# A two-layer graph network on eight cores: layer-norm statistics of three batches moved from VectorE to ScalarE, with a gated warm-up and new orders

## The chip, the cores and the metric

The kernel runs on all 8 NeuronCores of one Trainium2 chip. Each core handles 4 of the 32 batches, with the whole adjacency and all weights, and the cores exchange nothing. The metric is the device time of the slowest core, in microseconds. A core has five engines with a queue each: TensorE (PE in the profile; PEld is its weight load), VectorE (DVE), ScalarE (ACT), GpSimd (POOL) and SyncE (SP), which here only issues the transfers.

## The reference

The input x has 32 batches of 256 channels by 512 columns. The reference normalizes every channel row over its 512 columns and takes the relu, runs a first graph layer, adds the result to x, and does the same with a second graph layer. Cut to what matters here:

```
def layernorm(x):
    return (x - mean(x)) / sqrt(var(x) + 1e-5)        # over the last axis

h = maximum(layernorm(x), 0)
x = x + relu(adj @ (h @ softmax(leaky(q + k))) + b)   # q = wq . h,  k = wk . h
h = maximum(layernorm(x), 0)
z_l, z_g, v = h @ W_lang.T, h @ W_grav.T, h @ W_V.T
K = mix of row-normalized (relu(cos(z_l)) * adj) and (exp(-dist(z_g)) * adj), without the diagonal
x = x + (K @ v) @ W_O.T
```

The change touches the statistics (mean and variance) of the first layer norm, and the order of all the work.

## The kernel before

Every operand of a matmul is split in a high part, rounded to TensorE's reduced fp32, and a low part, the rest. A product then takes three matmuls (`three`, L664): high by high, high by low, low by high, which the profile shows as L665, L666 and L667. High parts are made by ScalarE, low parts by VectorE or GpSimd.

On a core the four batches n = 0 to 3 pass through layer 1, and in pairs through layer 2. Layer 1 of one batch goes as follows. The statistics of its two channel blocks give `rstd` and `nmr`; `h_make` normalizes, `h_high` and `h_low` split h; `adj_h` multiplies h by the adjacency, with the two vectors for q and k as extra columns (`adj_half` does batch 0 in two halves); `qk_take` takes q and k out. `q_tops`, `q_row` and `q_maximum` find the largest q over all partitions; from it come `arguments`, `columns`, `k_argument`, and with `k_row`, `less_row`, `v_exp` and `q_rows` the factored softmax: `p_high` and `p_low` (the weights, split), `z_part` and `z_column` (their sums), `rz_to_row` and `rz_rows` (one over the sums, as a row). `attend` multiplies, `over_z` divides, `relu_bias` and `residual` end the layer. Layer 2 begins with `stats(1, n, t)`, `h2_make`, `h2_transpose`, and the first `v_block`. In between, 16 `wov_part` products of V and O, independent of x, fill TensorE early on.

The order on each engine is written out by hand as a list of calls: GpSimd from L306, ScalarE from L523, TensorE from L852 and VectorE from L1240. An engine works through its list strictly in order, and a call that waits for a semaphore holds back all calls behind it. TensorE's calls carry in their last arguments the semaphore that says when their PSUM bank has been read and is free; the table that assigns banks to products stands from L112.

The transfers are all issued by SyncE, in one order: batch 0 and the adjacency, four blocks of V and O (`load_vo`), batch 1, the masked adjacency, W_lang, batch 2, W_grav, batch 3. Batches 2 and 3 land where blocks of V and O lay, so their issue waits (L199 and L200) until the low parts of these blocks are made:

```
if n >= 2:
    sp.wait_ge(s_wlo[V], n + 1)
    sp.wait_ge(s_wlo[O], n + 1)
sp.dma_start(x_res[:, n], x[n]).then_inc(s_xin[n][0], 16)
```

The statistics of layer 1 are VectorE's before: `stats(0, n, t)` runs one `bn_stats` per channel block, `moments` aggregates, `add_eps` makes the negative mean and the variance, and GpSimd's `norm_scale` raises the variance to the power -0.5. `stats(0, n, t)` waits for the transfer of batch n, and stands in VectorE's list amid the work on the batches before it. TensorE's list begins with `warm(30, bank[0])`, 30 transposes without use.

## Time and profile before

| | us |
|---|---|
| median of three runs | 173.09 |
| their range | 172.25 to 173.58 |
| the profiled execution | 174.24 |
| its span, slowest core (core 5) | 172.5 |
| spans of the eight cores | 167.7 to 172.5 |
| TensorE busy, of the span of core 5 | 162.1 (94%) |
| VectorE | 116.0 (67%) |
| ScalarE | 82.9 (48%) |
| GpSimd | 45.8 (27%) |

The page and the rows are of core 5, unless a row's heading names another core. Busy times count an engine's instructions, not its waiting. In a row of the timeline, the bracket at the end says how long the engine stood idle ahead of the instruction and what released it; "x3" means that three instructions in a row are merged. The granted clock of TensorE is given as a share of its full speed.

### The profile page before, as it was taken

Reading aid. Unit: us, or ns where it says so; the run is one execution under the profiler, and the core shown is the slowest. Engines: PE = TensorE matmul, PEld = TensorE weight load, DVE = VectorE, ACT = ScalarE, POOL = GpSimd, SP = SyncE. Lnnn points to the kernel's source line nnn. Section 1 sums busy time; section 2 is a strip of 40 time slices with the busy share of each in tenths; the row PEclk is TensorE's granted clock in tenths of the full one; section 3 lists DMA queues with packets and bytes.
Section 4 is the critical chain, followed back from the end, with each engine's and each line's share of the span. In section 5 each row is a group of like instructions: output and inputs, shape, how many; then the busy total and the mean of one; then the engine's idle time right before and its main releaser. Section 6 shows DMA issues by size and latency. Waiting matters only on the chain.

```text
span 172.5 us, 2758 instructions; the slowest of 8 cores (167.7 to 172.5 us)
## 1 busy us (share of the span) xinstructions
PE 162.1 (94%) x880; PEld 138.0 (80%) x880; DVE 116.0 (67%) x348; ACT 82.9 (48%) x167; POOL 45.8 (27%) x54
## 2 busy tenths in 40 slices
PE   6588995899999999999999999999999999999993
PEld 6486875789888798888898888988888989888883
DVE  0868939799978977738472951739880283987663
ACT  2369792598397569424151255435240450336220
POOL 1341863559925202900502570000000002000000
PEclk9999998799999999999999999999999999999999
DMA  4899884000000000000000000000000000110036
GB/s 115 240 312 261 260 239 160 0 2 0 4 0 0 2 4 0 0 0 0 6 0 0 0 0 2 4 0 2 0 0 4 0 0 0 62 64 2 0 130 235
DMA packets 3614, 9.09 MB, mean 53 GB/s; under 512 B 400, under 2 KB 912, under 8 KB 3600
## 3 DMA queue, kind: packets, MB, share of 16 engines
q1 hardware_dynamic: 3600, 8.92, 16.7%
q8 instruction: 7, 0.11, 0.3%
q14 instruction: 7, 0.06, 0.1%
HBM read 6.82 MB, written 2.10 MB: 52 GB/s over the span
## 4 chain that ended last, share of the span: by engine, by line
PE 72%; DVE 9%; DMA 8%; ACT 3%; issue 3%; POOL 2%; SPq 1%; DVEq 0%; ACTq 0%
PE bank L665 19%; PE bank L667 18%; PE bank L666 18%; PE bank L787 4%; PE bank L788 4%; DMA x_res<-x_dram 4%; DMA k_both<-w_vo_dram 4%; PE bank L670 3%; PE bank L752 2%; PE bank L800 2%; DVE p_lo L1090 2%; POOL z_lo L303 2%; DVE bn L1014 1%; ACT ha_hi L393 1%; PE bank L816 1%
## 5 line engine op out<-in xcount | busy, mean ns | idle before, releaser
L289 POOL TENSOR_TENSOR x_res<-x_res,y 128x512 f32<-128x512 f32 x8 | 10.3, 1290 | 22.8 <-ACT y L439 22.8
L1014 DVE BATCH_NORM_STATS2 bn<-x_res 128x6 f32<-128x512 f32 x16 | 10.6, 685 | 8.0 <-DMA x_res<-x_dram 7.7
L787 PE MATMUL bank<-z_hi 128*128 128x256 f32 x64 | 15.9, 288 | 0.0
L474 ACT ACTIVATE z_hi<-bank 128x512 fp32r<-128x512 f32 x16 | 9.2, 599 | 13.4 <-PE bank L667 13.4
L788 PE MATMUL bank<-z_hi,z_lo 128*128 128x256 f32 x64 | 15.5, 282 | 0.0
L1124 DVE SCALAR_TENSOR_TENSOR z_lo<-z_hi,bank 128x512 fp32r<-128x512 f32 x16 | 10.7, 682 | 6.7 <-ACT z_hi L474 6.7
L665 PE MATMUL bank<-ae_hi,h_hi 128*128 128x258 f32 x32 | 10.3, 321 | 4.3 <-DVE h_lo L1043 2.2
L293 POOL TENSOR_TENSOR r_norm<-sq_lm,minus_half 128x2 f32<-128x2 f32 x4 | 2.8, 701 | 39.7 <-DVE sq_lm L1142 39.7
L665 PE MATMUL bank<-wov_hi,ht_hi 128*128 128x512 f32 x32 | 13.1, 408 | 0.0
L665 PE MATMUL bank<-ht_hi,grav_hi 128*128 128x512 f32 x32 | 12.9, 403 | 0.0
L665 PE MATMUL bank<-p_hi,ha_hi 128*128 128x512 f32 x32 | 12.8, 402 | 0.0
L665 PE MATMUL bank<-ht_hi,lang_hi 128*128 128x512 f32 x32 | 12.7, 398 | 0.0
L667 PE MATMUL bank<-ht_hi,lang_lo 128*128 128x512 f32 x32 | 12.7, 396 | 0.0
L666 PE MATMUL bank<-ht_lo,lang_hi 128*128 128x512 f32 x32 | 12.7, 395 | 0.0
L666 PE MATMUL bank<-ht_lo,grav_hi 128*128 128x512 f32 x32 | 12.6, 395 | 0.0
L667 PE MATMUL bank<-ht_hi,grav_lo 128*128 128x512 f32 x32 | 12.6, 395 | 0.0
L666 PE MATMUL bank<-wov_lo,ht_hi 128*128 128x512 f32 x32 | 12.6, 395 | 0.0
L667 PE MATMUL bank<-wov_hi,ht_lo 128*128 128x512 f32 x32 | 12.6, 395 | 0.0
L667 PE MATMUL bank<-p_hi,ha_lo 128*128 128x512 f32 x32 | 12.5, 391 | 0.0
L666 PE MATMUL bank<-p_lo,ha_hi 128*128 128x512 f32 x32 | 12.5, 391 | 0.0
L788 PEld LDWEIGHTS bank<-z_hi,z_lo 128*128 128x128 f32 x64 | 12.2, 191 | 0.0
L787 PEld LDWEIGHTS bank<-z_hi 128*128 128x128 f32 x64 | 12.2, 191 | 0.0
(149 smaller groups left out, 445.1 us busy)
## 6 DMA issues: line engine op xcount, KB each, us to landing
out_dram<-x_res SPq DMA_DIRECT2D x7, 256.0 KB, 2.1
x_res<-x_dram SPq DMA_DIRECT2D x3, 512.0 KB, 7.9
k_both<-w_vo_dram SPq DMA_DIRECT2D x2, 512.0 KB, 7.6
x_res<-w_vo_dram SPq DMA_DIRECT2D x2, 512.0 KB, 9.9
h<-w_lang_t_dram SPq DMA_DIRECT2D x2, 512.0 KB, 12.8
k_both<-w_grav_t_dram SPq DMA_DIRECT2D x2, 512.0 KB, 8.7
x_res<-x_dram SPq DMA_DIRECT2D x2, 256.0 KB, 4.3
ae_f<-adj_ext_dram SPq DMA_DIRECT2D x2, 130.5 KB, 4.8
```

The lines of the kernel that those rows point to most:

```text
L289: pool.tensor_tensor(x_res[:, n, o], x_res[:, n, o], y[:, o], ALU.add).then_inc(s_x1[o], 1)
L303: pool.tensor_tensor(w_lo[k][:, t], own_f(k, t), w_hi[k][:, t].bitcast(fp32), ALU.subtract).then_inc(s_wlo[k], 1)
L474: act.activation(z_hi[:, e], z_bank[kind, i, e][:], ACT.Copy, scale=0.5).then_inc(s_zhi[kind], 1)
L665: pe.matmul(o, a_hi, b_hi, start=first, stop=False)
L666: pe.matmul(o, a_hi, b_lo, start=False, stop=False)
L667: return pe.matmul(o, a_lo, b_hi, start=False, stop=last)
L670: return pe.transpose(o, col.to_broadcast([128, 128]), ident[:])
L752: mm = pe.transpose(ht_bank[CB * n + t][:, d * 128:(d + 1) * 128], h2[:, n % 2, t, d * 128:(d + 1) * 128], ident[:])
L787: pe.matmul(o, z_hi[:, e, m], z_hi[:, e, own], start=e == 0, stop=False)
L788: mm = pe.matmul(o, z_lo[:, e, m], z_hi[:, e, own], start=False, stop=e == NB - 1)
L1014: dve.bn_stats(bn[:, layer, n, t], x_res[:, n, t]).then_inc(s_bn[layer], 1)
L1124: dve.scalar_tensor_tensor(out=z_lo[:, e], in0=z_hi[:, e].bitcast(fp32), scalar=-2.0, in1=z_bank[kind, i, e][:], op0=ALU.mult, op1=ALU.add ...
```

## The change

The statistics of batches 1 to 3 go to ScalarE. `sums(n, t)` copies a channel block into a buffer that nobody reads and lets the engine add up the elements; VectorE's `less_mean(n)` turns the two sums into negative means. `squares(n, t)` squares the block with the negative mean as bias, and adds up again; VectorE's `variance(n)` divides and adds the epsilon. Batch 0, and the second layer, keep `bn_stats`. `sums` waits for the batch's transfer, `squares` for `less_mean`.

The warm-up becomes 22 transposes at once, 3 more when `rstd` of the first block is there, and 4 more when its `h_hi` is. All four lists are reordered, and the bank table with them. In the diff, indentation is cut and lines are left out; after the declarations come GpSimd's list, ScalarE's new functions and list, TensorE's list, and VectorE's new functions and list, each as far as the start of layer 2 on the first batch. Further on the lists hold the same calls as before in another order.

```diff
--- before
+++ after
+sum_x, sum_sq = sb("sum_x", [128, B, CB]), sb("sum_sq", [128, B, CB])
+spare = (kt_hi[:, 0].rearrange("p t n -> p (t n)"), kt_lo[:, 0].rearrange("p t n -> p (t n)"))
...
-ha_bank = {(0, 1): bank[0], (0, 3): bank[1], (0, 2): bank[2], (0, 0): bank[3], (1, 0): bank[0],
-kr_bank = {0: bank[3], 1: bank[6], 2: bank[3], 3: bank[5]}
-num_bank = {(0, 0): bank[2], (0, 1): bank[3], (1, 0): bank[2], (1, 1): bank[4], (2, 0): bank[7],
+ha_bank = {(0, 0): bank[0], (0, 1): bank[1], (0, 3): bank[2], (0, 2): bank[3], (1, 0): bank[2],
+kr_bank = {0: bank[4], 1: bank[2], 2: bank[7], 3: bank[3]}
+num_bank = {(0, 0): bank[0], (0, 1): bank[5], (1, 0): bank[5], (1, 1): bank[2], (2, 0): bank[4],
...
+s_sum, s_nm, s_sumsq = sem("s_sum"), sem("s_nm"), sem("s_sumsq")
...
 weight_low(V, 0)
 weight_low(V, 1)
 weight_low(V, 2)
+weight_low(V, 3)
 norm_scale(0, 1)
-weight_low(V, 3)
 h_low(1, 0)
 h_low(1, 1)
 norm_scale(0, 2)
 weight_low(LANG, 0)
 weight_low(LANG, 1)
-norm_scale(0, 3)
 h_low(2, 0)
 h_low(2, 1)
+residual(0, 0)
+norm_scale(0, 3)
+residual(0, 1)
 weight_low(LANG, 2)
-residual(0, 0)
+norm_scale(1, 0)
 weight_low(LANG, 3)
-residual(0, 1)
 h_low(3, 0)
 h_low(3, 1)
-norm_scale(1, 0)
 residual(1, 0)
 residual(1, 1)
 norm_scale(1, 1)
...
     act.wait_ge(s_wov, d + 1)
     copy(wov_hi[:, d], wov_bank[d][:]).then_inc(s_ovhi, 1)
+def sums(n, t):
+    act.wait_ge(s_xin[n][0], 16)
+    if CB * n + t - CB >= 2:
+        act.wait_ge(s_sumsq, CB * n + t - CB - 1)
+    act.activation(spare[t], x_res[:, n, t], ACT.Copy, accum_out=sum_x[:, n, t:t + 1]).then_inc(s_sum, 1)
+def squares(n, t):
+    act.wait_ge(s_nm, n)
+    act.wait_ge(s_sum, CB * n)
+    act.activation(spare[t], x_res[:, n, t], ACT.Square, bias=nmean[:, 0, n, t:t + 1],
+                   accum_out=sum_sq[:, n, t:t + 1]).then_inc(s_sumsq, 1)
 def h_make(n):
     act.wait_ge(s_nmr[0], n)
...
 weight_high(V, 0)
 weight_high(V, 1)
 weight_high(O, 1)
+weight_high(V, 2)
+k_argument(0)
+columns(0)
 weight_high(O, 2)
-columns(0)
-k_argument(0)
 ha_high(0, 0)
 ha_high(0, 1)
 ha_high(0, 2)
 ha_high(0, 3)
+v_exp(0)
 weight_high(O, 3)
-weight_high(V, 2)
-v_exp(0)
+sums(1, 0)
+sums(1, 1)
+weight_high(V, 3)
+squares(1, 0)
+squares(1, 1)
 q_rows(0)
 v_column(0)
-weight_high(V, 3)
+weight_high(LANG, 0)
 h_make(1)
 h_high(1, 0)
 h_high(1, 1)
-weight_high(LANG, 0)
+sums(2, 0)
+sums(2, 1)
 wov_high(0)
+wov_high(1)
+squares(2, 0)
+squares(2, 1)
+rz_rows(0)
+wov_high(2)
 weight_high(LANG, 1)
-weight_high(LANG, 2)
-weight_high(LANG, 3)
-wov_high(1)
-wov_high(2)
 h_make(2)
-rz_rows(0)
 k_argument(1)
 columns(1)
-v_column(1)
-v_exp(1)
-wov_high(3)
 h_high(2, 0)
 ha_high(1, 0)
 ha_high(1, 1)
+h_high(2, 1)
 ha_high(1, 2)
 ha_high(1, 3)
-h_high(2, 1)
+v_exp(1)
+sums(3, 0)
+sums(3, 1)
 relu_bias(0, 0)
+squares(3, 0)
+squares(3, 1)
+relu_bias(0, 1)
+wov_high(3)
+weight_high(LANG, 2)
+v_column(1)
+q_rows(1)
 h_make(3)
-relu_bias(0, 1)
-q_rows(1)
+weight_high(LANG, 3)
 h_high(3, 0)
 h_high(3, 1)
+columns(2)
 k_argument(2)
-columns(2)
 ha_high(2, 0)
 ha_high(2, 1)
+h2_make(0)
 ha_high(2, 2)
+rz_rows(1)
 ha_high(2, 3)
-rz_rows(1)
-h2_make(0)
+ht_high(0, 0)
 relu_bias(1, 0)
-ht_high(0, 0)
 ht_high(0, 1)
+v_exp(2)
+weight_high(GRAV, 0)
 relu_bias(1, 1)
-v_exp(2)
...
-def warm(times, o, *free):
-    ready(*free)
+def warm(times, o, *since):
+    ready(*since)
     pe.wait_ge(s_ident, 2)
     for _ in range(times):
         pe.transpose(o[:, 0:128], ident[:], ident[:])
...
     if k == NB - 1:
         mm.then_inc(s_wov, 1)
-warm(30, bank[0])
+warm(22, bank[0])
+warm(3, bank[0], s_first_rstd, 1)
+warm(4, bank[0], s_hhi, 1)
+adj_half(0, 0)
 adj_half(1, 0)
 adj_half(3, 0)
 adj_half(2, 0)
-adj_half(0, 0)
 adj_half(0, 1)
 adj_half(1, 1)
 adj_half(2, 1)
 adj_half(3, 1)
+q_row(0)
+k_row(0, s_qmax, 1)
+wov_part(0, 0)
+wov_part(2, 0)
 wov_part(3, 0)
-q_row(0)
-wov_part(2, 0)
 wov_part(2, 1)
-less_row(0, s_qmax, 1)
-k_row(0, s_halo, 1)
+wov_part(2, 2)
 wov_part(3, 1)
-wov_part(0, 0, s_halo, 4)
+less_row(0, s_halo, 1)
 wov_part(0, 1)
+wov_part(0, 2)
 wov_part(1, 0, s_halo, 3)
 wov_part(1, 1)
-wov_part(0, 2)
 wov_part(1, 2)
-wov_part(3, 2)
 wov_part(0, 3)
-wov_part(2, 2)
 wov_part(1, 3)
 wov_part(2, 3)
-adj_h(1, 0, s_halo, 2)
-adj_h(1, 1, s_zsum, 4)
-adj_h(1, 2, s_ovlo, 1)
-adj_h(1, 3)
-rz_to_row(0, s_ovlo, 2)
+wov_part(3, 2)
 wov_part(3, 3)
-q_row(1, s_ovlo, 3)
-k_row(1, s_qmax, 2)
+rz_to_row(0, s_zsum, 4)
+adj_h(1, 0, s_halo, 4)
+adj_h(1, 1, s_ovlo, 1)
+adj_h(1, 2, s_ovlo, 2)
+adj_h(1, 3, s_halo, 2)
+q_row(1, s_plo, 4)
 attend(0, 0, s_rz, 1)
-attend(0, 1, s_plo, 4)
-less_row(1, s_halo, 6)
-adj_h(2, 0, s_halo, 5)
-adj_h(2, 1, s_halo, 7)
-adj_h(2, 2, s_halo, 8)
-adj_h(2, 3, s_y, 2)
-attend(1, 0, s_y, 1)
-q_row(2, s_plo, 8)
-attend(1, 1, s_ovlo, 4)
+k_row(1, s_halo, 5)
+attend(0, 1, s_halo, 6)
+less_row(1, s_halo, 8)
+adj_h(2, 0, s_halo, 7)
+adj_h(2, 1, s_y, 1)
+adj_h(2, 2, s_ovlo, 3)
+adj_h(2, 3, s_qmax, 2)
+attend(1, 0, s_y, 2)
+q_row(2, s_ovlo, 4)
+attend(1, 1, s_plo, 8)
+k_row(2, s_qmax, 3)
 rz_to_row(1, s_zsum, 8)
-adj_h(3, 0, s_qmax, 3)
-adj_h(3, 1, s_halo, 9)
-adj_h(3, 2, s_rz, 2)
-h2_transpose(0, 0, s_halo, 10)
-h2_transpose(0, 1, s_halo, 11)
-adj_h(3, 3, s_y, 3)
-k_row(2, s_halo, 12)
-v_block(0, 0, s_htlo, 1)
-q_row(3, s_htlo, 2)
+h2_transpose(0, 0, s_halo, 9)
+h2_transpose(0, 1, s_halo, 10)
+adj_h(3, 0, s_rz, 2)
+adj_h(3, 1, s_halo, 11)
+adj_h(3, 2, s_y, 3)
+adj_h(3, 3, s_htlo, 1)
+v_block(0, 0, s_htlo, 2)
...
     for t in range(CB):
         dve.bn_aggr(mv[:, layer, n, t], bn[:, layer, n, t]).then_inc(s_mv[layer], 1)
+def less_mean(n):
+    dve.wait_ge(s_sum, CB * n)
+    dve.tensor_scalar(nmean[:, 0, n], sum_x[:, n], -1.0 / N, None, ALU.mult).then_inc(s_nm, 1)
+def variance(n):
+    dve.wait_ge(s_sumsq, CB * n)
+    dve.tensor_scalar(var[:, 0, n], sum_sq[:, n], 1.0 / N, LN_EPS, ALU.mult, ALU.add).then_inc(s_var[0], 1)
 def add_eps(layer, n):
     dve.wait_ge(s_mv[layer], CB * (n + 1))
     dve.tensor_scalar(nmean[:, layer, n], mv[:, layer, n, :, 0], -1.0, None, ALU.mult)
...
 stats(0, 0, 0)
 first_moments(0)
 first_add_eps(0)
+ae_low(0)
 h_make(0)
-ae_low(0)
 stats(0, 0, 1)
 first_moments(1)
 first_add_eps(1)
...
 h_low_scaled(0)
 ae_low(1)
 h_low_scaled(1)
-weight_low(O, 0)
 qk_take(0, 0)
 qk_take(0, 1)
 qk_take(0, 2)
...
 q_tops(0)
 q_maximum(0)
 arguments(0)
+weight_low(O, 0)
 weight_low(O, 1)
 weight_low(O, 2)
+p_high(0, 0)
+p_high(0, 1)
 ha_low(0, 0)
+p_high(0, 2)
+p_high(0, 3)
+less_mean(1)
 ha_low(0, 1)
 ha_low(0, 2)
+variance(1)
 ha_low(0, 3)
 weight_low(O, 3)
-stats(0, 1, 0)
-stats(0, 1, 1)
-moments(0, 1)
-add_eps(0, 1)
-p_high(0, 0)
-p_high(0, 1)
-p_high(0, 2)
-p_low(0, 0)
 z_part(0, 0)
 z_part(0, 1)
+p_low(0, 0)
 z_part(0, 2)
-stats(0, 2, 0)
-stats(0, 2, 1)
 z_part(0, 3)
-moments(0, 2)
+z_column(0)
+p_low(0, 1)
+less_mean(2)
 wov_low(0)
-add_eps(0, 2)
-p_high(0, 3)
+wov_low(1)
+p_low(0, 2)
+variance(2)
+p_low(0, 3)
 qk_take(1, 0)
 qk_take(1, 1)
-z_column(0)
-wov_low(1)
-wov_low(2)
 qk_take(1, 2)
 qk_take(1, 3)
-stats(0, 3, 0)
 q_tops(1)
-p_low(0, 1)
 q_maximum(1)
-stats(0, 3, 1)
 arguments(1)
-moments(0, 3)
-p_low(0, 2)
-p_low(0, 3)
+wov_low(2)
+ha_low(1, 0)
+ha_low(1, 1)
+over_z(0, 0)
+ha_low(1, 2)
+ha_low(1, 3)
 p_high(1, 0)
-add_eps(0, 3)
 p_high(1, 1)
 p_high(1, 2)
 p_high(1, 3)
-ha_low(1, 0)
+less_mean(3)
 p_low(1, 0)
-ha_low(1, 1)
-over_z(0, 0)
-wov_low(3)
-ha_low(1, 2)
 over_z(0, 1)
-ha_low(1, 3)
 p_low(1, 1)
+qk_take(2, 0)
+qk_take(2, 1)
+variance(3)
 p_low(1, 2)
 p_low(1, 3)
-qk_take(2, 0)
-z_part(1, 0)
-qk_take(2, 1)
 qk_take(2, 2)
 qk_take(2, 3)
-z_part(1, 1)
-q_tops(2)
+wov_low(3)
 stats(1, 0, 0)
 stats(1, 0, 1)
+q_tops(2)
+moments(1, 0)
+add_eps(1, 0)
 q_maximum(2)
+z_part(1, 0)
+arguments(2)
+z_part(1, 1)
 z_part(1, 2)
-arguments(2)
 z_part(1, 3)
-moments(1, 0)
 z_column(1)
-add_eps(1, 0)
 ha_low(2, 0)
-over_z(1, 0)
 ha_low(2, 1)
 ha_low(2, 2)
-qk_take(3, 0)
-qk_take(3, 1)
+over_z(1, 0)
 over_z(1, 1)
-ha_low(2, 3)
-qk_take(3, 2)
 ht_low(0, 0)
 ht_low(0, 1)
-qk_take(3, 3)
-q_tops(3)
-stats(1, 1, 0)
-stats(1, 1, 1)
+qk_take(3, 0)
 p_high(2, 0)
 p_high(2, 1)
+ha_low(2, 3)
+qk_take(3, 1)
+qk_take(3, 2)
+qk_take(3, 3)
+stats(1, 1, 0)
+q_tops(3)
+stats(1, 1, 1)
+q_maximum(3)
+p_high(2, 2)
+p_high(2, 3)
 moments(1, 1)
-p_high(2, 2)
 add_eps(1, 1)
-q_maximum(3)
 arguments(3)
-p_high(2, 3)
 p_low(2, 0)
...
```

## Rows read from the trace of the kernel before

**Rows 1.** Spans and granted clock by core, from the view of all cores:

```profile
core 0: 171.5 us, clock 0.990
...
core 5: 172.5 us, clock 0.989
core 6: 170.6 us, clock 1.000
core 7: 167.7 us, clock 1.000
```

**Rows 2.** The page's slices: PE busy, in tenths, in 40 equal slices:

```profile
PE   6588995899999999999999999999999999999993
```

**Rows 3.** Windows of core 5: busy us of each engine, clock, DMA share:

```profile
core 5: us, PE busy (x) PEld busy (x) DVE busy (x) ACT busy (x) POOL busy (x), PEclk, DMA share, GB/s
...
20.00:25.00 5.00, 5.00 (x24) 3.91 (x22) 2.87 (x8) 4.44 (x8) 4.01 (x5) 1.00 0.84 215
25.00:30.00 5.00, 2.97 (x18) 2.56 (x17) 4.11 (x15) 1.69 (x5) 1.37 (x4) 0.87 0.52 197
30.00:35.00 5.00, 4.24 (x23) 3.73 (x22) 3.89 (x13) 3.19 (x8) 2.41 (x2) 0.79 0.00 0
35.00:40.00 5.00, 5.00 (x24) 4.09 (x23) 5.00 (x13) 4.15 (x10) 3.68 (x4) 1.00 0.01 2
```

**Rows 4.** Timeline of PE on core 5: start us, us, instruction:

```profile
8.88 0.36 PE L665 MATMUL bank<-ae_hi,h_hi 128*128 128x258 f32 x1 [2.23 <-DVE h_lo L1043]
...
27.89 0.39 PE L665 MATMUL bank<-ae_hi,h_hi 128*128 128x258 f32 x1 [1.97 <-DVE kt_lo L1101]
...
34.26 0.48 PE L665 MATMUL bank<-p_hi,ha_hi 128*128 128x512 f32 x1
```

**Rows 5.** Timeline of VectorE on core 5 (`kt_lo` holds `z_part`'s terms):

```profile
21.45 0.08 DVE L1101 DVE_READ_ACCUMULATOR kt_hi<-c_row,col_v,bank 128x1 f32 x1
...
25.89 1.29 DVE L1014 BATCH_NORM_STATS2 bn<-x_res 128x6 f32<-128x512 f32 x2 [3.02 <-DMA x_res<-x_dram]
27.10 0.73 DVE L1101 SCALAR_TENSOR_TENSOR kt_lo<-c_row,col_v,bank 128x512 fp32r<-128x512 f32 x1
```

**Rows 6.** Chain that ended last, core 5: start us, us, what:

```profile
53.98 0.39 PE bank L665
54.37 0.23 PE bank L666
```

**Rows 7.** Timeline of ScalarE on core 5:

```profile
0.80 1.28 ACT L351 ACT_TABLE_LOAD   x1 [0.80 <-PEq L1517]
...
12.95 0.63 ACT L351 ACTIVATE v_hi<-x_res 128x512 fp32r<-128x512 f32 x1 [0.46 <-DMA x_res<-w_vo_dram]
...
14.35 1.57 ACT L393 ACTIVATE ha_hi<-bank,col_b 128x256 fp32r<-128x256 f32 x4
...
20.56 1.53 ACT L376 ACTIVATE h<-x_res,nmr,rstd 128x512 f32<-128x512 f32 x2 [0.97 <-POOL nmr L277]
21.99 1.14 ACT L351 ACTIVATE h_hi<-h 128x512 fp32r<-128x512 f32 x2
...
24.03 1.67 ACT L351 ACTIVATE lang_hi<-h 128x512 fp32r<-128x512 f32 x3
...
39.49 0.69 ACT L439 ACTIVATE y<-bank,ae_f 128x512 f32<-128x512 f32 x1 [0.85 <-DVE bank L1112]
```

**Rows 8.** Timeline of GpSimd on core 5:

```profile
19.11 1.14 POOL L274 TENSOR_TENSOR rstd<-var,minus_half 128x2 f32<-128x2 f32 x1 [0.68 <-DVE var L1024]
...
22.69 2.56 POOL L283 TENSOR_TENSOR h_lo<-h,h_hi 128x512 fp32r<-128x512 f32 x2 [0.91 <-ACT h_hi L351]
```

**Rows 9.** Timeline of SyncE on core 5: the issue of batch 2:

```profile
18.46 0.33 SPq L201 DMA_DIRECT2D x_res<-x_dram  x1
```

**Rows 10.** Timeline of PE on core 6, its first matmul:

```profile
9.47 0.36 PE L665 MATMUL bank<-ae_hi,h_hi 128*128 128x258 f32 x1 [2.89 <-DVE h_lo L1043]
```

**Rows 11.** Timeline of ScalarE on core 0, the third weight block:

```profile
15.02 0.63 ACT L351 ACTIVATE v_hi<-x_res 128x512 fp32r<-128x512 f32 x1 [3.01 <-DMA x_res<-w_vo_dram]
```

342 lines of the change are left out of this document (171 added, 171 removed).

## The prediction

> **What bounds the kernel now.** I read the cores first [rows 1]: 167.7 to 172.5 us, and the two slowest, 5 and 0, are the ones whose granted clock is under 1. The profiled execution took 174.24 us, 1.74 more than its longest span, and 1.15 more than the median of the three runs, 173.09. Changes of 1% (1.73 us) and less I count as no change, as measurements of this kernel tell no finer. Next the slices [rows 2]: TensorE (PE) is full from the ninth slice (34.5 us) almost to the end, so what the change can win lies ahead of that. In the windows of that stretch on core 5 [rows 3] PE has 2.97 of 5 us in 25 to 30 and the clock is at 0.87 and then 0.79, so that 5 x 0.13 + 5 x 0.21 = 1.7 us of PE time are lost to the lower of its two levels (1.2 and 2.4 GHz). PE's own rows [rows 4] name the waits: 2.23 us for the first `h_lo`, then 1.97 us for a bank that `z_part(0, 3)` has to read first. VectorE's rows [rows 5] tell why that one is late: `stats(0, 2, 0)` stands ahead of it and waits 3.02 us for the third batch of x. All before `v_block(0, 0)`, which starts at 53.98 [rows 6], is the stretch to compare; the 118.5 us behind it I take as unchanged.
>
> **The change part by part.** *VectorE loses* six statistics, 1.29 us a pair [rows 5], and their aggregations. The sum and variance forms that come instead are as small as the two they replace. Some 4 us leave an engine that is off the path almost everywhere.
>
> *ScalarE gains* twelve passes. No row shows one with a sum, so I bound it: below by a plain copy, 1.67/3 = 0.56 us [rows 7], above by an activation with two pointers, 1.53/2 = 0.77. I take 0.56 for the sum and 0.69 for the square (one pointer, as y's row), each with 0.08 for reading the sum, as VectorE's row for that has it [rows 5, 7]: 0.64 and 0.77, thus 2.82 us a batch and 8.5 in all (bounds 6.7 and 10.2). ScalarE is busy 4.44 + 1.69 + 3.19 + 4.15 = 13.5 of the 20 us from 20 to 40 [rows 3]. Its 6.5 us of idle time are where two of three batches must fit: from here on it is nearly full, and its order decides.
>
> The page "ScalarE: Activation LUTs" of the Trainium skill (What ACT_TABLE_LOAD costs) prices an activation at 186 ns + 0.833 ns an element, 93 ns more for each pointer, 93 ns less back to back. The twelve would be 6.8 us by that, an estimate, with no price for the read of the sum.
>
> *The walk.* I follow core 5 through the new queues, with the old durations. Small operations and the step between two engines are taken at 0.1 to 0.3 us.
>
> 1. The gated warm-up replaces 30 transposes by 22 + 3 + 4. Their last four wait for `h_hi` and are over before `h_lo` is, so they cost nothing. `ae_low(0)` ahead of `h_make(0)` puts `h_lo(0)` back by 0.1: first matmul at 9.0, adjacency done at 12.1.
> 2. PE now runs `q_row(0)` and `k_row(0)` ahead of every `wov_part`. `k_argument(0)` is queued behind `weight_high(V, 2)`, which like `weight_high(O, 2)` before it waits for the third weight load: 12.95 on core 5 [rows 7]. `k_pos` comes at 13.8, `k_row` ends near 14.3, and `weight_low(O, 0)`, moved behind `arguments(0)`, is ready at 14.1. The 16 parts (48 matmuls at 0.23 us [rows 6], 11 us) with `less_row` then fill PE to 26.0; before they had started at 12.25.
> 3. Batch 1 goes through ScalarE: four `ha_high` (1.57 [rows 7]) to 16.0, exponentials and O3 to 17.5, two sums to 18.8, V3, two squares to 20.75. Then VectorE's variance at 20.9, GpSimd's power (1.14 [rows 8]) and product to 22.3, `h_make(1)` 1.53 and `h_high` 1.14 to 25.0, and GpSimd's two `h_low` (2.56 [rows 8]) to 27.0, against 25.25 before. PE reaches the second half of `adj_h(1, 0)` some 0.2 us too early, and then waits a little for `wov_low`, queued behind `less_mean(2)`; it is through batch 1's adjacency at 29.75.
> 4. The third batch's load waits for V2 and O2, whose low parts come at 15.1 and 15.3 instead of 18.4, so it is issued 3 us earlier than 18.46 [rows 9]. With the old 7.4 us (18.46 to 25.87) it lands at 22.8, and ScalarE asks for it at 25.0. The wait of 1.97 us, and the lower clock behind it, go. Should it take 3 us longer, `sums(2, 0)` waits; behind it `wov_high(0)` and `squares(2, 0)`, then `variance(2)`, `p_low(0, 3)` and PE.
> 5. `variance(2)` comes at 28.9 and `p_low(0, 3)`, the `qk_take`s and `q_tops(1)` behind it on VectorE, so `q_row(1)` runs at 30.2 after 0.45 idle, and the first attend starts at 30.5; before that was 34.26 [rows 4], with `k_row(1)` already done.
> 6. Four more short waits follow. `k_row(1)` waits 0.4 for `ha_low(1, 0)`, late because `h_make(2)` stands ahead of it on ScalarE. `q_row(2)` waits 0.4 for `q_tops(2)`, behind `stats(1, 0, 1)`, behind `residual(0, 1)`, which GpSimd now has behind `norm_scale(0, 3)`. `rz_to_row(1)` waits 0.35 for `z_column(1)`, `h2_transpose(0, 0)` 0.4 for `h2_make(0)`.
> 7. `v_block(0, 0)` starts at 51.75 instead of 53.98, with the same work done: 2.2 us ahead, so core 5 has 170.3.
>
> *Other cores* shift with what starts the chain of step 2. Core 6, with its first matmul at 9.47 [rows 10] instead of 8.88, is bound by the query maximum and comes 0.3 later: 170.6, what it has now [rows 1]. Core 0 gets the third weight load at 15.02 [rows 11], 2.07 later than core 5, with nothing on ScalarE to catch up: 172.4. The early core 7 gets slower, but stays below the others. The gate may also spare core 0 the early drop in its clock [rows 1], but there the weight load decides. In dense parts further on no order gives PE less work; each new wait only costs.
>
> **The rivals.** *A: the short waits don't come* (faster). For it: an order of the same kind left PE no gap after 34.5 us [rows 2], although ScalarE feeds it there too. Against it: ScalarE's idle time is used up [rows 3]. Without the five waits (2.05 us), and with no late weight load, the slowest core has 170.6 - 2.05 = 168.6, the kernel 170.3.
>
> *B: the clock falls in the new gap* (slower). Between the adjacency and `wov_part(0, 0)` PE has only five transposes in 2.2 us on core 5, and 4 us on one like core 0. Core 5's clock fell after 1.97 us of waiting [rows 3, 4]; core 6's stayed after 2.89 [rows 1, 10], so it is not certain. It decides where the third weight load comes later than the query maximum, and costs 1.7 us, the loss of core 5 [rows 3]: 172.4 + 1.7 + 1.74 = 175.8.
>
> The page "TensorE: Matmul & The Clock Gate" of the Trainium skill (HAM oscillation — how this bites in real kernels) speaks against this order too: a PE that waits between bursts of matmuls is set back to half its clock. Core 5 agrees with it, core 6 does not.
>
> *C: Square needs another activation table.* There is one load, 1.28 us, for Copy, Relu, Exp and Identity [rows 7]; if Square is not among them, two switches for each of three batches make 6 x 1.28 = 7.7 us on a full ScalarE: 181.
>
> *D: the load, not VectorE, was the bound all along*, and ScalarE only takes over the wait for the third batch. That is step 4 without the earlier issue, and gives the profiled 174.24 again, no change.
>
> **How the numbers follow.** With a late weight load on one core the walk gives 172.4 + 1.74 = 174.1, without one 170.6 + 1.74 = 172.3. The middle is 173.2; I take 172.8, since seven of eight cores are nearer the lower end. Against the median that is no change. The chance of this forecast, D in it, is 0.46, of A 0.28, of B 0.20, of C 0.02, and 0.04 is left for waits behind 54 us that I have not followed. Faster by over 1% (under 171.4): A and a little of the forecast, 0.30. Slower by over 1% (over 174.8): B, C and the rest, 0.24. Same: 0.46. The range goes from A's 170.3 to B's 175.8. For the forecast alone it is 171.4 to 174.3.
>
> **What would show it.** In the changed profile: PE's wait for `z_part` and its clock between 25 and 35 gone on every core (step 4); ScalarE over 90% busy from 13 to 50; the idle time between the first adjacency and `k_row(0)` at 1.5 us or more, with or without a lower clock (step 2, B); short waits of 0.3 to 0.5 for `q_top`, `ha_lo`, `z_inv` and h2 (steps 5, 6); passes with a sum of 0.6 to 0.8 us. The forecast is wrong if the first attend starts before 29.5 on the slowest core (A), if the clock is low between 12 and 18 there (B), or if waits appear behind 60 us.

## The result: slower by under 1%, and every core nearly equal

Eighteen runs of the changed kernel have a median of 174.75 us, eighteen of the kernel before, taken beside them, one of 174.26 us (the three runs known at the prediction had 173.09). The ratio is **1.008, 95% interval 1.0053 to 1.0107**. The forecast was 172.8 us against 173.09, a little under the time before; the kernel went the other way. The ratios here and below take fast executions alone, and that leaves out, beside the runs near 190 us, whatever lies over 1.5% above the fastest of the same kernel: of the kernel before 22 of the 104 executions in the table, at 174.61 to 176.57 us, where single cores had falls of the clock as in the others. With all but the runs near 190 us the two medians are 174.64 and 174.15 us, 1.003. So the change costs 0.3 to 0.8%.

The profiled execution took 174.53 us; the view of all cores of the changed kernel:

```profile
core 0: 171.0 us, clock 1.000
core 1: 171.2 us, clock 1.000
core 2: 171.9 us, clock 0.990
core 3: 171.2 us, clock 1.000
core 4: 170.6 us, clock 0.998
core 5: 172.8 us, clock 0.990
core 6: 170.9 us, clock 0.990
core 7: 171.4 us, clock 1.000
```

Against [rows 1] the spread has gone from 4.8 us to 2.2, but from below: core 7 went from 167.7 to 171.4 and core 5 stayed where it was. The page's slices, PE and its clock, answer [rows 2]:

```profile
PE   6787999889979999999999999999999999999993
PEclk9969999999999999999999999999999999999999
```

PE is full from the thirteenth slice (52 us) on, so here too the difference lies ahead of that. The windows of core 5 answer [rows 3]; columns as there:

```profile
25.00:30.00 5.00, 4.95 (x28) 4.03 (x27) 4.96 (x13) 5.00 (x12) 2.54 (x2) 1.00 0.32 97
30.00:35.00 5.00, 4.51 (x28) 3.82 (x26) 3.90 (x11) 4.21 (x12) 3.38 (x4) 1.00 0.00 0
```

The hole of [rows 3] is gone: PE has 4.95 of 5 us at full clock where it had 2.97 at 0.87, and ScalarE (fourth figure) is busy without a break. So the wait for batch 2 went, as forecast, and the gain was given back elsewhere on the same core, and more than given back on the cores that never had that wait. Where, two timelines of PE show: its first adjacency matmul, every row with idle time after it, and the first row of `v_block(0, 0)`. Core 1 of the kernel before:

```profile
8.33 0.36 PE L665 MATMUL bank<-ae_hi,h_hi 128*128 128x258 f32 x1 [1.08 <-DVE h_lo L1043]
...
13.92 0.47 PE L665 MATMUL bank<-v_hi,z_hi 128*128 128x512 f32 x1 [0.63 <-DVE v_lo L982]
...
29.96 0.62 PE L670 MATMUL bank<-ident,k_pos 128*128 128x128 f32 x4 [0.89 <-DVE q_max L1068]
...
47.84 1.06 PE L752 MATMUL bank<-ident,h 128*128 128x128 f32 x8 [0.16 <-DVE ha_lo L1058]
```

Core 0 of the changed kernel, at full clock like the other:

```profile
9.08 0.36 PE L692 MATMUL bank<-ae_hi,h_hi 128*128 128x258 f32 x1 [0.62 <-DVE h_lo L1080]
...
12.62 0.32 PE L697 MATMUL bank<-ident,q_top 128*128 128x128 f32 x1 [0.44 <-DVE q_top L1101]
...
13.93 0.62 PE L697 MATMUL bank<-ident,k_pos 128*128 128x128 f32 x4 [0.99 <-DVE q_max L1105]
...
26.88 0.39 PE L692 MATMUL bank<-ae_hi,h_hi 128*128 128x258 f32 x1 [0.16 <-POOL h_lo L286]
...
30.42 0.29 PE L697 MATMUL bank<-ident,q_top 128*128 128x128 f32 x1 [0.49 <-issue]
...
34.12 0.65 PE L697 MATMUL bank<-ident,k_pos 128*128 128x128 f32 x4 [0.57 <-DVE ha_lo L1095]
...
48.18 0.62 PE L697 MATMUL bank<-ident,z_inv 128*128 128x128 f32 x4 [1.11 <-DVE z_inv L1144]
...
52.52 0.39 PE L692 MATMUL bank<-wov_hi,ht_hi 128*128 128x512 f32 x1
```

Behind the first matmul the old order left PE idle for 0.63 + 0.89 + 0.16 = 1.68 us, the new one for 0.44 + 0.99 + 0.16 + 0.49 + 0.57 + 1.11 = 3.76: 2.1 us more, in six short waits of which each looks harmless. Over the whole stretch, in the windows of core 1 of the kernel before and core 0 of the changed one, PE (the second figure) was busy just as long:

```profile
8.33:49.98 41.65, 39.73 (x232) 33.38 (x232) 37.56 (x110) 32.86 (x70) 26.09 (x25) 1.00 0.39 126
```

```profile
9.08:52.52 43.44, 39.66 (x231) 33.68 (x232) 37.85 (x96) 40.49 (x96) 25.35 (x25) 1.00 0.39 118
```

So the loss is waiting, not work. The first query row, the first key row, the next query row and `z_inv` wait on every core of the changed kernel, the next key row on six, `h_lo` on four.

Since the slowest of eight cores makes the time, the rest is read from many executions. Each lists the span and mean granted clock of every core. A fall from 2.4 to 1.2 GHz that loses 1.7 us of some 172, as in [rows 3], shows as a mean of 0.99; I count a core as at full clock from 0.995 up. The table has all kernels of this study: the executions that the comparison uses, the mean span of the cores at full clock, the share of cores that had a fall, the mean span of the slowest core, and the ratio to the runs of the kernel before beside the same set. The second and the third set of these ran on two other chips than the first, so between sets I compare ratios and spans at full clock. The line of 97 has all 104 executions of the three sets but seven near 190 us.

| kernel | executions | full clock, us | cores with a fall | slowest core, us | median of all runs, us | ratio (95%) |
|---|---|---|---|---|---|---|
| before, beside after to e8_before_v2 | 39 | 169.51 | 18% | 171.65 | 174.26, 173.93 | 1 |
| before, beside c1_args_wov, f1_fill, h1_actstats, b8_v2_warm | 15 | 169.46 | 17% | 171.83 | 174.14 | 1 |
| before, beside a3_karg, c2_all, h2_actstats | 20 | 169.51 | 27% | 172.48 | 174.30 | 1 |
| before, 97 of 104 | 97 | 169.50 | 22% | 172.33 | 173.98 | |
| after | 14 | 171.27 | 56% | 172.88 | 174.75 | 1.0080 (1.0053 to 1.0107) |
| e1_args | 5 | 170.56 | 78% | 173.82 | 175.68 | 1.0113 (1.0052 to 1.0174) |
| e3_vstats | 6 | 172.65 | 50% | 174.77 | 176.67 | 1.0162 (1.0120 to 1.0203) |
| e4_wov | 12 | 171.75 | 18% | 173.18 | 174.84 | 1.0107 (1.0066 to 1.0148) |
| e5_short | 12 | 170.42 | 52% | 172.93 | 174.49 | 1.0053 (1.0019 to 1.0087) |
| b0_before | 10 | 169.45 | 24% | 172.16 | 174.04 | 1.0038 (0.9996 to 1.0081) |
| g1_before_gate | 12 | 169.69 | 19% | 171.97 | 173.71 | 1.0003 (0.9962 to 1.0045) |
| e2_ungated | 12 | 171.22 | 41% | 172.90 | 174.44 | 1.0087 (1.0048 to 1.0126) |
| e8_before_v2 | 11 | 169.31 | 14% | 170.96 | 172.76 | 0.9965 (0.9931 to 0.9999) |
| c1_args_wov | 12 | 170.78 | 17% | 172.16 | 173.86 | 1.0006 (0.9972 to 1.0040) |
| f1_fill | 12 | 171.59 | 12% | 172.81 | 174.42 | 1.0069 (1.0024 to 1.0114) |
| a3_karg | 11 | 171.50 | 15% | 172.99 | 174.77 | 1.0040 (1.0000 to 1.0080) |
| c2_all | 12 | 171.14 | none | 171.86 | 173.50 | 0.9969 (0.9935 to 1.0003) |
| h1_actstats | 5 | | all | 179.50 | 181.36 | 1.0474 (1.0401 to 1.0546) |
| h2_actstats | 4 | | all | 180.28 | 182.37 | 1.0469 (1.0414 to 1.0525) |
| b8_v2_warm | 6 | 169.34 | none | 170.05 | 171.95 | 0.9892 (0.9843 to 0.9941) |

An undisturbed core of the changed kernel needs 171.27 - 169.51 = 1.76 us more than one of the kernel before, and more than twice as many cores have a fall. The slowest core had one in 13 of the 14 executions. The kernel before lost its time on one or two cores out of eight, the changed one on all of them. The last line is a kernel that beats both.

### The profile page after: what moved, and what is told of

The parts are those of the page before. It is cut to its first block, busy times and chain, and to the rows that moved or that the text cites. A ratio compares the mean times of both kernels' runs of the same rounds, so it can differ in the third digit from the quotient of the medians.

```text
span 172.8 us, 2780 instructions; the slowest of 8 cores (170.6 to 172.8 us)
## 1 busy us (share of the span) xinstructions
PE 163.2 (94%) x879; PEld 138.5 (80%) x879; DVE 115.0 (67%) x336; ACT 89.8 (52%) x191; POOL 44.5 (26%) x54
## 4 chain that ended last, share of the span: by engine, by line
PE 80%; DVE 5%; issue 4%; ACT 4%; DMA 3%; POOL 2%; DVEq 0%; ACTq 0%; POOLq 0%
PE bank L692 21%; PE bank L693 21%; PE bank L694 21%; PE bank L814 4%; PE bank L815 4%; PE bank L697 3%; DMA x_res<-x_dram 3%; PE bank L779 2%; PE bank L827 2%; POOL h_lo L286 1%; ACT ha_hi L408 1%; PE bank L843 1%; DVE kt_lo L1138 1%; DVE q_less L1110 1%; DVE bn L1043 1%
## 5 line engine op out<-in xcount | busy, mean ns | idle before, releaser
L1043 DVE BATCH_NORM_STATS2 bn<-x_res 128x6 f32<-128x512 f32 x10 | 6.7, 686 | 10.4 <-DMA x_res<-x_dram 5.5
L1127 DVE SCALAR_TENSOR_TENSOR p_lo<-bank,col_c,p_hi 128x512 fp32r<-128x512 f32 x16 | 11.4, 742 | 0.0
```

Of the source, the lines that this page charges most:

```text
L1043: dve.bn_stats(bn[:, layer, n, t], x_res[:, n, t]).then_inc(s_bn[layer], 1)
L1127: dve.scalar_tensor_tensor(out=p_lo[:, c % RING], in0=kr_bank[n][:], scalar=col_c[:, n, j:j + 1], in1=p_hi[:, c % RING].bitcast(fp32), op0 ...
```

## The experiments

### First: which part of the change costs

Theory then: six short waits on every core (two of them stretched because a small VectorE operation is held by GpSimd), and the gap behind the adjacency, where the clock falls. Rivals: ScalarE's passes as such; the order as such.

**The small operation.** The subtraction behind the query maximum, `arguments(n)` at L1110, has 512 elements. Timelines of VectorE and of GpSimd, core 0 of the changed kernel:

```profile
31.08 1.26 DVE L1110 TENSOR_SCALAR q_less<-qk,q_max 128x4 f32<-128x4 f32 x1
...
44.63 1.20 DVE L1110 TENSOR_SCALAR q_less<-qk,q_max 128x4 f32<-128x4 f32 x1
```

```profile
29.78 2.53 POOL L306 TENSOR_TENSOR lang_lo<-h,lang_hi 128x512 fp32r<-128x512 f32 x2
...
44.50 1.30 POOL L306 TENSOR_TENSOR lang_lo<-h,lang_hi 128x512 fp32r<-128x512 f32 x1
```

Both times it is over within 0.04 us of GpSimd's subtraction: 32.34 against 32.31, 45.83 against 45.80. On the core at full clock of the kernel before the same two took 0.21, with GpSimd idle, and 0.50, to 43.79 us, where a GpSimd subtraction ended at 43.77. Behind the first stand the columns, `ha_high(1, *)` and the key row's wait of 0.57, behind the second `z_part(1, *)` and `z_column(1)` with the wait of 1.11. The page "SBUF — State Buffer" of the Trainium skill (Who interferes with whom) says that such scalar operations may take the port pair that VectorE shares with GpSimd, and that whoever comes second is blocked until the first instruction ends; the two ends above agree. e1_args reads the queries where the matmul left them, in the banks:

```diff
-                dve.tensor_scalar(q_less[:, n], qk[:, n, :, 0], q_max[:, n:n + 1], None, ALU.subtract
-                                  ).then_inc(s_arg, 1)
+                for j in range(NB):
+                    last = dve.tensor_scalar(q_less[:, n, j:j + 1], ha_bank[n, j][:, C:C + 1],
+                                             q_max[:, n:n + 1], None, ALU.subtract)
+                last.then_inc(s_arg, 1)
```

> The changed kernel, but arguments(n) reads the q column from its PSUM bank instead of the copy in SBUF (four small operations of VectorE in place of one). Theory 1, the held operation: in the changed kernel's trace q_less of batches 1 and 2 takes 1.26 and 1.20 us instead of 0.23 and ends when GpSimd's lang_lo ends; PE then waits 0.6 for ha_lo and 1.1 for z_inv. If that hold is the cost, q_less takes under 0.5 in sum, the z_inv wait falls from 1.1 to 0.3 or less, the ha_lo wait to 0.2 or less, and the time falls by 0.8 to 1.7 us: 1.008 of the kernel before becomes 0.998 to 1.003. Theory 2, ScalarE is the bound between 13 and 50 us: what is won on VectorE is waited for at ScalarE, the time falls by less than 0.4 us, ratio 1.006 to 1.010. Theory 3, the clock: more cores have a lower clock because of PE's gap ahead of k_row(0); no change, ratio 1.007 to 1.010.

Measured: timelines of VectorE, GpSimd and PE, core 0 of e1_args:

```profile
33.00 0.59 DVE L1111 TENSOR_SCALAR q_less<-bank,q_max 128x1 f32<-128x1 f32 x4
```

```profile
30.99 2.52 POOL L306 TENSOR_TENSOR lang_lo<-h,lang_hi 128x512 fp32r<-128x512 f32 x2
```

```profile
48.86 0.62 PE L697 MATMUL bank<-ident,z_inv 128*128 128x128 f32 x4 [0.69 <-DVE z_inv L1146]
```

Four operations now take 0.59 us while GpSimd is at work (0.21 each); the key row's wait is gone, as theory 1 has it, and that for `z_inv` is 0.69 where it has 0.3 or less: the hold made 0.42 of the 1.11 us. Cores at full clock need 170.56 us, 0.7 less than in the changed kernel. These are only nine cores, but c1_args_wov against e4_wov, below, gives 170.78 against 171.75 for the same edit. So the hold is real and its price is shown. But the kernel got no faster, 175.68, as theory 3 has it: three quarters of the cores had a fall, those with two needed 173.5 us, and in each of the five executions the slowest was one of these.

**The statistics alone, taken back.** e3_vstats keeps every order of the change and lets VectorE take the statistics again, at the places of `less_mean` and `variance`:

```diff
-            sums(1, 0)
-            sums(1, 1)
...
-            less_mean(1)
+            stats(0, 1, 0)
+            stats(0, 1, 1)
...
-            variance(1)
+            moments(0, 1)
+            add_eps(0, 1)
```

> The changed kernel with all its orders and its warm-up, but the statistics of batches 1 to 3 back on VectorE: stats(0, n, 0) and (0, n, 1) stand where less_mean(n) stood, moments and add_eps where variance(n) stood, and the twelve passes of ScalarE are gone. Theory 2, ScalarE is the bound: 2.64 us a batch leave it (two passes of 0.61, two of 0.71), batch 1's h comes 2 us or more earlier, and the time falls by 1.5 to 3 us, ratio 0.992 to 1.000. Theory 1, the held operations: q_less stays held, the time changes by less than 0.5 us, ratio 1.005 to 1.010. Theory 3, the order is the cost (the gap, the reordered queues) and not the passes: no change or slower, as VectorE gets 4 us back.

Measured: 176.67 us, cores at full clock at 172.65. At these places in the new order, VectorE's statistics cost a core 1.4 us more than ScalarE's passes: the loss doesn't go away when the statistics alone go back.

**The passes' length.** e5_short lets each pass read 8 of the 512 columns, so that the statistics it gives are of a part of x:

```diff
-                act.activation(spare[t], x_res[:, n, t], ACT.Copy, accum_out=sum_x[:, n, t:t + 1]).then_inc(s_sum, 1)
+                act.activation(spare[t][:, 0:8], x_res[:, n, t, 0:8], ACT.Copy, accum_out=sum_x[:, n, t:t + 1]).then_inc(s_sum, 1)
```

> The changed kernel, but each of the twelve passes of ScalarE reads 8 of the 512 columns, so the statistics of batches 1 to 3 are not those of the reference; every wait stays. The passes then take about 0.2 to 0.35 us each instead of 0.61 and 0.71, 4 to 5 us less on ScalarE up to 41 us. Theory 2, ScalarE's time is the cost: the first attend starts 2 us or more earlier, 1.5 to 3 us faster, ratio 0.992 to 1.000. Theory 1, the held operations are the cost: the waits for ha_lo and z_inv stay and the time falls by less than 0.7 us. Theory 3: less than 0.5 us.

Measured: cores at full clock at 170.42, 0.85 less, so about half of the 1.76 us goes with the length of the passes; theory 2 had 1.5 to 3. But half of the cores had a fall, as before, the slowest core has 172.93, and the kernel gains 0.3 us. ScalarE's time is part of every core's way; the slowest core kept its time.

**The gap.** e4_wov puts two weight products ahead of the first query and key row, as the old order has one:

```diff
-            q_row(0)
-            k_row(0, s_qmax, 1)
             wov_part(0, 0)
+            q_row(0)
             wov_part(2, 0)
+            k_row(0, s_qmax, 1)
```

with `weight_low(O, 0)` ahead of `qk_take(0, 0)` on VectorE, so that the products can run there.

> The changed kernel, but PE runs wov_part(0, 0) ahead of q_row(0) and wov_part(2, 0) ahead of k_row(0), and VectorE makes weight_low(O, 0) ahead of qk_take(0, 0), as the kernel before did: the gap between the first adjacency and the wov parts is filled with 1.4 us of work. Theory 3, the gap on PE and the clock falls in it: 0.7 to 1.7 us faster, ratio 0.998 to 1.004, and fewer cores with a clock under 0.995. Theory 2, ScalarE is the bound: PE has the work done earlier and then waits longer for h_lo of batch 1; less than 0.4 us, ratio 1.006 to 1.010. Theory 1: as theory 2.

Measured: the falls went from 56% of the cores to 18%, and the time did not move (174.84): cores at full clock got 0.5 us longer, as the first key row now comes later (14.01 - 8.38 = 5.63 us behind the first matmul on core 0 of its profile, 13.93 - 9.08 = 4.85 in the changed kernel). Theory 3 had 0.7 to 1.7 us to win. But the slowest core still had a fall in 8 of the 12 executions (173.49 us on average, 172.55 in the other four): the falls were thinned out, and with eight cores one was mostly left.

### Second: the parts of the change on the old kernel, and the warm-up

b0_before is the old kernel again, for its cores.

> The kernel before, unchanged, run for the spans and granted clocks of all its cores in many executions. In the one profiled execution the six cores at full clock had 167.7 to 170.6 us (mean 169.0) and the two whose clock had fallen once 171.5 and 172.5. Theory 1 (the slowest core of the kernel before is set by a late load of x, or a fall of the clock, on one or two of its eight cores, while the changed kernel gives all eight a longer way): full-clock cores again near 169, some 2 us under the 171.2 of the changed kernel, and about a quarter of the cores with a fall; the slowest core near 172.5, the kernel near 174.3. Rival (the profiled execution was a lucky one): most cores near 171 in the other executions, and the new order then costs nothing of its own.

Measured: 169.45 us at full clock, 24% of the cores with a fall, at 171.86; with the other executions of the kernel before in the table this is the picture of theory 1. The profiled execution was not a lucky one.

g1_before_gate is the old kernel with the change's gated warm-up:

```diff
-            warm(30, bank[0])
+            warm(22, bank[0])
+            warm(3, bank[0], s_first_rstd, 1)
+            warm(4, bank[0], s_hhi, 1)
```

> The kernel before with the gated warm-up of the change alone. Theory 1 (the gate neither delays the adjacency nor keeps the clock up): 174.3 us, ratio 1.000, the falls of the clock as frequent as in the kernel before. Rival 2 (the gate keeps the clock up in 8 to 16 us): no fall there, about 1 us less on the cores that had one, so the kernel at 173.5, ratio 0.996. Rival 3 (the gate causes falls, as its waits leave TensorE idle before the first adjacency matmul): falls in 8 to 20 us on half the cores, as in the changed kernel, and 175 us.

e2_ungated is the reverse of it on the changed kernel.

> The changed kernel with the fixed warm-up of 30 transposes put back. Theory 1 (the falls of the clock in the changed kernel come from the gap between the adjacency and the first weight product, not from the warm-up): about the same share of cores with a fall as with the gate (over half), full-clock cores at 171.2, the kernel at 174.7. Rival 3 (the gate causes them): a quarter of the cores or fewer have a fall, and the kernel takes 173.7 to 174. Rival 2 (the gate avoids some): more than three quarters of the cores have a fall, or many have two, and the kernel takes 175.5.

Measured: 1.0003 and 1.0087; 19% of the cores with a fall against 18% in the old kernel, 41% against 56% in the changed one, where theory 1 had over half. The gate as it is neither helps nor costs anything that shows in the time.

e8_before_v2 takes one step of the change alone, the third V block earlier on ScalarE, which frees its staging buffers earlier:

```diff
             k_argument(0)
+            weight_high(V, 2)
             ha_high(0, 0)
...
             weight_high(O, 3)
-            weight_high(V, 2)
             v_exp(0)
```

> The kernel before with one step of the change alone: the high part of the third V block stands behind the first k argument on ScalarE, so that its weight buffers come free earlier and the load of batch 2 of x is issued about 2 us earlier. Statistics, order of TensorE and warm-up are those of before. Theory 1 (this is the useful part of the change, and the rest of the new order costs about 2 us on every core): the wait for kt_lo at 27 us is gone on all cores, and with it the fall of the clock behind it; the slowest core is then one with a late first batch or a fall at 8 to 16 us, 170 to 171.5, the kernel 172 to 173.3, ratio 0.990 to 0.995, faster than both. Rival (the wait only moves: ScalarE is put back by the earlier V block and the adjacency's high parts with it): each core some 0.5 us longer, 174.3, ratio 1.000.

Measured: 0.9965 (0.9931 to 0.9999). PE's waits on its slowest core, core 6 (what waited, for whom, us in total, times, longest):

```profile
PE bank L665 <- DVE h_lo L1043: 1.8, 1, 1.8
PE bank L682 <- POOL ident L261: 1.6, 1, 1.6
PE bank L670 <- DVE q_max L1068: 0.9, 1, 0.9
PE bank L665 <- DVE v_lo L982: 0.6, 1, 0.6
```

The wait for `kt_lo` of [rows 4] is not among them, nor in the profile of any other core, and the slowest core went from 171.65 to 170.96. This one line is the part of the change for which a gain was measured. What is left on that core is the first line, the wait for the first `h_lo`, and a fall of the clock behind it.

### Third: do the two losses add, and is it the gap or the start?

c1_args_wov has the edits of e1_args and e4_wov together.

> The changed kernel with the edits of e1_args and e4_wov together: the small query maximum read in four operations from the matmul banks, and two of the weight products moved ahead of the query row and the key row of batch 0. Theory 1 (two separate losses, which add: VectorE's small operation held by GpSimd makes the way 0.7 us longer on every core, and the gap behind the adjacency costs a fall of the clock on over half the cores): full-clock cores at 171.27 - 0.7 + 0.5 = 171.1, about a fifth of the cores with a fall, the slowest core at 172.4, the kernel at 174.1, ratio 1.004. Rival (the falls come wherever TensorE gets ahead, whatever fills the gap): falls on over half the cores as in e1_args, the kernel at 175.5.

Measured: 173.86 us, 17% with a fall, 170.78 at full clock: the losses add, as forecast to 0.3 us. The changed kernel is then level with the one before.

f1_fill puts six transposes that nobody reads into the gap:

```diff
+            warm(2, bank[5])
             q_row(0)
+            warm(4, bank[5])
             k_row(0, s_qmax, 1)
```

> The changed kernel with six transposes that nobody reads in the gap of batch 0: two ahead of the query row, four ahead of the key row. No wait is added or removed. Theory 1 (the gap behind the adjacency makes the clock fall, and that costs a core about 1 us): the share of cores with a fall goes from 56% to 25% or less, full-clock cores stay at 171.3, and the kernel takes 173.8 to 174.1. Rival (the falls belong to the first wait, for the first h, or to the work that follows): the share stays over 45% and the kernel at 174.7.

Measured: the falls went to 12% of the cores, so the gap makes the clock fall, as theory 1 has it. But the kernel took 174.42, not 173.8 to 174.1, and the slowest core went only from 172.88 to 172.81. Two things stand against it. Cores at full clock got 0.3 us longer (171.59), and in 6 of the 12 executions the slowest core still had a fall: 173.18 us on average there, 172.43 in the other six. What a fall behind the adjacency costs differed by core. The windows of cores 6 and 2 of the changed kernel, which both had theirs there:

```profile
12.00:20.00 8.00, 6.68 (x26) 5.35 (x27) 6.24 (x13) 7.37 (x20) 3.32 (x3) 0.79 0.97 290
```

```profile
12.00:20.00 8.00, 6.16 (x21) 4.80 (x22) 6.40 (x14) 7.82 (x21) 3.17 (x3) 0.79 0.95 295
```

Both lose 8 x 0.21 = 1.7 us of PE time. From its first matmul to `v_block(0, 0)` core 6 had 52.34 - 8.36 = 43.98 us and core 2, which also waited 1.03 us for its first weight product, 53.18 - 8.51 = 44.67, against 43.4 to 43.8 on the cores 0, 1, 3 and 4 at full clock. Over all executions of the changed kernel a core with one fall, wherever it came, needs 172.22 us, 0.95 more than one without. The timeline of PE on the slowest core, 6, of f1_fill shows what else remains:

```profile
16.02 0.69 PE L697 MATMUL bank<-ident,k_pos 128*128 128x128 f32 x4 [2.85 <-issue]
```

The key row waits 2.85 us, where the others wait 0.3 to 2.0: on ScalarE its argument stands behind `weight_high(V, 2)`, and that behind a late third weight load, the case of core 0 in the prediction [rows 11].

### Fourth: what sets the slowest core

a3_karg is the changed kernel with the key argument ahead of that block:

```diff
-            weight_high(V, 2)
             k_argument(0)
             columns(0)
+            weight_high(V, 2)
```

> The changed kernel with the first k argument and the first columns ahead of the third V block on ScalarE, where they no longer stand behind the third weight load. Theory 1 (on the slow cores of the changed kernel this load holds up the key row of batch 0, and the fall of the clock only goes with that wait): the waits of 1.5 to 2.9 us ahead of the first key row are gone (0.8 to 1.3, for the query maximum, stay), falls on about a third of the cores, the slowest core from 172.9 to 172.2, the kernel at 174.0, ratio 1.003. Rival (the weight products behind the key row need the same load, so the wait moves to them): 1 to 2 us of wait ahead of the first weight product, 174.6, ratio 1.008.

Measured: 15% with a fall, and 174.77 us. Against the kernel before beside it that is 1.0040 (1.0000 to 1.0080), nearer theory 1's 1.003 than the 1.0080 of the changed kernel, but the intervals overlap, so whether time was won is open; cores at full clock (171.50) and the slowest core (172.99) are no shorter than in the changed kernel. The two slowest cores of a3_karg, from the view of all cores, and the key row on core 2:

```profile
core 2: 172.9 us, clock 0.990
core 3: 173.3 us, clock 0.990
```

```profile
15.10 0.62 PE L697 MATMUL bank<-ident,k_pos 128*128 128x128 f32 x4 [0.76 <-DVE q_max L1105]
```

The key row waits 0.76 on every core of this profile, for the query maximum and not for a load, and no core waits ahead of its first weight product, so the wait that the rival has is not there. These two are the cores with the other trouble, a fall during the first adjacency, as on core 5 of the changed kernel, whose windows are:

```profile
8.00:12.00 4.00, 3.16 (x17) 2.96 (x18) 2.40 (x6) 3.25 (x7) 1.67 (x2) 0.75 1.01 305
12.00:16.00 4.00, 2.79 (x17) 2.43 (x16) 1.83 (x8) 1.40 (x6) 2.85 (x3) 0.82 0.96 303
```

Such a core loses 4 x 0.25 + 4 x 0.18 = 1.7 us of PE time ahead of all the work that hangs on the adjacency, and 54.34 - 9.49 = 44.85 us lie between its first matmul and `v_block(0, 0)`. So there are two causes for a slow core, a late third weight load and a late first batch with a fall behind it, each on few of the eight cores; and curing the one, or most of the falls in the gap, leaves the other: here too the slowest core had a fall in 8 of 11 executions (173.19 us, 172.47 in the other three). c2_all takes all edits together: the queries from the banks, the two products, the key argument and a longer warm-up (30, then four behind `rstd`, four behind `h_hi`).

> The changed kernel with four edits together: the small query maximum read in four operations from the matmul banks, two weight products ahead of the first query and key row, the first k argument ahead of the third V block, and the longer gated warm-up (30, four and four). Theory 1 (these are the curable losses; the order itself keeps short waits of about 1.3 us for batches 1 and 2 on every core): full-clock cores at 170.5 to 170.8, no more than 5% of the cores with a fall, the slowest core at 171.5, the kernel at 173.2, ratio 0.996, still 1.2 above b8_v2_warm. Rival (the order has no loss of its own): full-clock cores at 169.5, the kernel at 172.0 as b8_v2_warm.

Measured: not one core with a fall; in the profiled execution all cores lie between 170.5 and 171.1 us, the medians of its dies are

```profile
die 0 (median of its cores): 170.7 us, clock 1.000
die 1 (median of its cores): 170.9 us, clock 1.000
```

173.50 us, 0.9969 (0.9935 to 1.0003). Cores at full clock need 171.14, half a microsecond more than forecast; the rival (169.5) is out. Against b8_v2_warm, below, which has the old order and the same warm-up, 171.14 - 169.34 = 1.8 us remain. Some 0.5 of that may belong to the two products ahead of the rows, which cost as much in e4_wov; the rest stays with the new order and its statistics.

b8_v2_warm is e8_before_v2 with the same longer warm-up and nothing else:

```diff
             warm(30, bank[0])
+            warm(4, bank[0], s_first_rstd, 1)
+            warm(4, bank[0], s_hhi, 1)
```

> The kernel e8_before_v2 (order of before, with the third V block early) with a warm-up that is also longer: 30 transposes, then four behind the first rstd and four behind the first high part of h, where the change has 22, three and four. Theory 1 (what is left in e8_before_v2 are the cores with a late first batch of x, whose clock falls after the first wait, in 8 to 14 us): the share of cores with a fall goes from 14% to 5% or less, the slowest core from 171.0 to 170.3, the kernel from 172.75 to 172.1, ratio to the kernel before 0.992. Rival (the gate doesn't keep the clock up, as in g1_before_gate, where 19% still fell): share and time as in e8_before_v2, 172.8; if the longer warm-up holds up the adjacency, 173.2.

Measured: **171.95 us, 0.9892 (0.9843 to 0.9941)**, faster than both kernels, and no fall on any core. The timeline of PE on its core 5:

```profile
1.62 6.59 PE L682 MATMUL bank<-ident 128*128 128x128 f32 x38 [1.62 <-POOL ident L261]
8.78 0.36 PE L665 MATMUL bank<-ae_hi,h_hi 128*128 128x258 f32 x1 [0.57 <-DVE h_lo L1045]
```

Thirty-eight transposes keep PE at work until 8.21, and 0.57 us of idle time is left where [rows 4] has 2.23. The gate alone didn't do it (g1_before_gate), and length alone wasn't tried.

### The statistics on ScalarE in the old order

h1_actstats puts the passes into the queues of e8_before_v2, sums and squares of a batch ahead of its `h_make`, `less_mean` and `variance` in place of VectorE's statistics, and `norm_scale(0, 3)` two places later.

> The kernel e8_before_v2 (order of before, with the third V block early) with the other part of the change alone: statistics of batches 1 to 3 by ScalarE in two passes, VectorE's statistics of these batches left out, the rest in its old order but for the third norm of GpSimd, two places later. Theory 1 (the passes are worth having where VectorE is late and cost little on ScalarE: in the changed kernel's order putting them back on VectorE cost 1.4 us): full-clock cores at 169.3 or up to 0.7 us less, the kernel 172.0 to 172.8. Rival 1 (in the old order VectorE's statistics were hidden, and ScalarE's 2.64 us a batch put back the h of batch 1 and the high parts behind it): full-clock cores 0.5 to 1.5 us longer, the kernel at 173.3 to 174.3.

Measured: 181.36 us, far outside both. On PE there was a wait of 2.6 us for `z_lo`: GpSimd's `weight_low(V, 3)` stood behind `norm_scale(0, 1)`, which waited 6.15 us for the variance. The change has these two the other way round, and I had not taken that over. h2_actstats does, on b8_v2_warm, and moves three LANG blocks and the high parts of the weight product:

```diff
+            weight_low(V, 3)
             norm_scale(0, 1)
-            weight_low(V, 3)
...
+            wov_high(1)
+            wov_high(2)
             weight_high(LANG, 1)
-            weight_high(LANG, 2)
-            weight_high(LANG, 3)
-            wov_high(1)
-            wov_high(2)
```

> The kernel b8_v2_warm (order of before, third V block early, longer gated warm-up) with statistics of batches 1 to 3 by ScalarE, better placed than in h1_actstats: the last V low part ahead of the norm of batch 1 on GpSimd, two of the high parts of the weight product and their low parts ahead of what waits for batch 2's statistics, three LANG blocks later. Theory 1 (h1_actstats lost its time by what stood behind the passes in the queues): the wait of 2.6 us for z_lo and that of 1.6 for wov_lo are gone, full-clock cores at 170 to 172, the kernel at 172.5 to 174.5. Rival (in the old order ScalarE has no room for the passes, whatever stands behind them): 176 us or more.

Measured: 182.37 us. PE's longest waits on core 0 of h2_actstats:

```profile
PE bank L697 <- issue: 3.8, 1, 3.8
PE bank L692 <- POOL h_lo L286: 2.3, 2, 1.8
PE bank L692 <- ACT y L454: 1.9, 1, 1.9
```

The wait for `z_lo` is gone, others came: the 3.8 us are for the key row of batch 1, whose argument stands on ScalarE behind `h_make(2)` and the sums of batch 3. In these two placements the old order has no room for the passes; a third wasn't tried, so that none would do is not shown. Together with e3_vstats (old statistics in the new order, 1.0162) this suggests that order and statistics belong together, and that the pair is still slower than the old pair with one line moved.

## Why the prediction was wrong, by its own steps

- **Steps 1 and 2** hold in kind. The gate is free (g1_before_gate), and between the adjacency and the first key row PE stood idle for 0.44 + 0.99 us on core 0 and 1.2 to 2.1 on the eight cores. On core 5 itself the adjacency was over at 14.1 instead of 12.1: its first matmul came at 9.49, and a fall during the adjacency, which the walk does not have, did the rest.
- **Step 3**: the passes were priced 0.64 and 0.77 us, 2.82 a batch. The timeline of ScalarE on core 5 has

```profile
19.19 0.65 ACT L378 ACTIVATE kt_hi<-x_res 128x512 fp32r<-128x512 f32 x1
19.71 0.22 ACT L378 ACTIVATION_READ_ACCUMULATOR kt_hi<-x_res 128x1 f32 x1
19.80 0.65 ACT L378 ACTIVATE kt_lo<-x_res 128x512 fp32r<-128x512 f32 x1
...
20.94 0.74 ACT L383 ACTIVATE kt_hi<-x_res,nmean 128x512 fp32r<-128x512 f32 x1
21.55 0.21 ACT L383 ACTIVATION_READ_ACCUMULATOR kt_hi<-x_res,nmean 128x1 f32 x1
21.64 0.74 ACT L383 ACTIVATE kt_lo<-x_res,nmean 128x512 fp32r<-128x512 f32 x1
```

  which is one every 0.61 and 0.70 us, 2.62 a batch. The read of the sum has 0.21 us, not 0.08, but most of it lies under its neighbours. No second table load appears: **rival C** is out.
- **Step 4** holds: batch 2's wait and the low clock behind it are gone on every core, and e8_before_v2 shows that this step does it alone. The load was issued at 17.38 us on core 5, whose clock had fallen before, instead of 18.46 [rows 9], and at 16.53 on core 0 instead of 19.95: 1.1 and 3.4 us earlier, where 3 was forecast, and both were enough. **Rival D** is out.
- **Step 5** holds: the query row of batch 1 waits 0.49 us (0.45 forecast).
- **Step 6** came near in its sum and missed in its parts. It has four waits of 1.55 us together; core 0 of the profile has two of them, 1.68 us. Those for `q_tops(2)` and `h2_make(0)` stayed away; that for `ha_low(1, 0)` came with 0.57 (0.4 forecast), that for `z_column(1)` with **1.11 where 0.35 was put down**. What was missed is the held subtraction: VectorE's small operations were taken at 0.1 to 0.3 us, and one took 1.2 beside a GpSimd subtraction. That the sum is near is luck.
- From the first matmul to `v_block(0, 0)` the prediction has 51.75 - 9.0 = 42.75 us, core 0 of the changed kernel 52.52 - 9.08 = 43.44. Of these 0.7 us, 0.14 lie ahead of batch 1's query row, 0.13 in the waits of step 6, and 0.4 in PE's work behind, 20.4 us in the trace where the walk has 21.55 - 1.55 = 20.0.
- **Step 7, "Other cores" and "How the numbers follow" are where the forecast failed.** The gain of 2.2 us was worked out on core 5, the one core with the long wait for batch 2 and the fall behind it. A core without them, core 1 of the kernel before, has 41.65 us where the walk has 42.75: by the walk's own sum it loses 1.1 us, and in the kernel's time that was put at nothing ("The early core 7 gets slower, but stays below the others": it went from 167.7 to 171.4). Measured over all executions, a core at full clock loses 1.76 us. Then 172.8 was taken from below the middle of 172.3 and 174.1 "since seven of eight cores are nearer the lower end". The slowest of eight decides, in each execution: when every core is put at the slow end, any of them that meets a late load or a fall is the slowest, and the slowest core needed 172.88 us on average.
- The prediction's own upper case, a core with a late third weight load, gave 174.1; with the 0.7 us of the point before this is 174.8, and 174.75 was measured. That agreement is partly luck: in the profiled execution the slowest core, 5, had its third load at 13.16 us, hardly late against 12.95 [rows 7], and was slow by a late first batch and a fall in the adjacency.
- **Rival A** failed: three of the five waits came, and they were the dear ones. (The five add up to 2.00 us, not 2.05, which changes nothing.) **Rival B** came as a mechanism (56% of the cores had a fall, and filling the gap left 12%), where it was given a chance of 0.20, and its price was too high: a core with a fall needed 0.95 us more than one without, not 1.7. Its sign, a low clock between 12 and 18 us on the slowest core, came too (0.82 between 12 and 16 on core 5, above), but that fall began in the adjacency, ahead of the gap. The rule that the prediction cites from the page "TensorE: Matmul & The Clock Gate" of the Trainium skill (HAM oscillation — how this bites in real kernels) agrees with e4_wov and f1_fill, where filling the gap kept the clock up on most cores.

What stays open: which moves make up the 1.8 us that c2_all still has over b8_v2_warm at full clock. In c2_all's profile the waits for the first `v_lo` (1.11), a `h_lo` (0.34), the query row (0.49) and `z_inv` (0.69) are 2.63 us on core 0, against 1.68 on core 1 of the kernel before; the rest was not followed.

## What to carry to other kernels

Of a kernel on eight cores, price a change on the undisturbed cores too and ask which core will be the slowest afterwards; a wait that only the slowest core has is best removed by the one move that removes it, not by an order that makes all cores wait a little. Where several causes each slow one core in eight, curing one shows little: count the cores with each, look at how often the slowest core is among them, and cure them together before giving up on any. A small operation is not always short: look up what GpSimd does at that moment.

## What the runs showed of the hardware

- A VectorE subtraction of 128x4 from SBUF to SBUF took 1.26 and 1.20 us beside a GpSimd subtraction, to whose end it held out, and 0.21 without one (core 1 of the kernel before); four of 128x1 that read PSUM took 0.21 each beside the same GpSimd subtraction (e1_args).
- The same loss of 1.7 us to the lower clock cost core 5 1.1 to 1.4 us when it came during the first adjacency (44.85 against 43.4 to 43.8, above). When it came behind the adjacency, it cost 0.2 to 0.6 on core 6 (43.98), and 0.9 to 1.2 on core 2 (44.67) together with a wait of 1.03.
- ScalarE's read of a sum shows as 0.21 us in the trace and costs about 0.1 in the spacing: on core 5 the instruction behind a copy of 0.65 started 0.52 us after it, the one behind a pass of 0.65 with its sum 0.61 after.
